# Routing moved between the stages of a two-layer attention and mixture-of-experts kernel, and its blank fill issued in long pieces

### Which function is being tuned?

```python
logits = flat @ router_w.T                          # 2048 tokens x 32 experts
scores = jnp.sqrt(jax.nn.softplus(logits))
_, idx = jax.lax.top_k(scores + expert_bias, 4)
topv = jnp.take_along_axis(scores, idx, axis=1)
topv = topv / (topv.sum(axis=-1, keepdims=True) + 1e-20)
out = sum over experts e of p[:, e] * clamped_swiglu(flat, gate_w[e], up_w[e], down_w[e])   # I = 128, clip at 7
out = out + clamped_swiglu(flat, shared_gate_w, shared_up_w, shared_down_w)
```

### Which lines change?

Four things. In the first attention the fourth chunk (two tiles) is taken out of the slots, so that 12 tiles are routed there, and the last batch, four tiles, at the head of `experts`. In `experts` every tile is turned once (`turn_tile`, `keep_tile` into `xT_all`) for the logits and the shared expert both, where a routed tile was turned twice before; the norm of two chunks comes ahead, the logits and exponent of chunk b+1 come before the ranks of chunk b, and the plan is made one round earlier, ahead of the last weights. In the second layer router and bias are loaded before the down weights, and VectorE waits for them behind its first norms. The fill of `dispatched` is 4 DMAs with pieces of 4,224 bytes, read from the query, key and value weights in SBUF, in place of 128 with pieces of 528 bytes read from zeros; it is issued ahead of the load of the gate and up weights.

```diff
--- before.py
+++ after.py
@@ -254,12 +254,11 @@
 
-    def logit(self, pe, i):
+    def logit(self, pe, i, turned):
 
         q, j = self.tile(i)
-        pe.wait_ge(self.xr_ready, i + 1)
         for c in range(2):
-            mm = pe.matmul(self.p_logit[:, j * E:(j + 1) * E], self.xr[:, i % 2, c, :], self.router[:, c, :],
+            mm = pe.matmul(self.p_logit[:, j * E:(j + 1) * E], turned[:, c, :], self.router[:, c, :],
                            start=(c == 0), stop=(c == 1), skip_group_check=True)
@@ -395,7 +394,7 @@
             for b in range(t // TJ + 1):
-                pool.wait_ge(self.sb["filled"][b], 16 * E)
+                pool.wait_ge(self.sb["filled"][b], 16)
         pool.indirect_dma_start(self.xs_d, bass.IndirectOffsetOnAxis(ap=self.posi[:, t, k:k + 1], axis=0),
@@ -441,7 +440,6 @@
         masks = zT[:, :, :, :].rearrange("p a b n -> p (a b n)")[:, 0:C_AT[-1] - C_KEPT]
-        zero = buf("zero", [P, ROW // 2])
 
@@ -455,7 +453,6 @@
         v_ones, cast, dve_done = sem("v_ones"), sem("cast"), sem("dve_done")
-        zero_ready = sem("zero_ready")
         var0_ready, std0_ready, rstd0_ready = sem("var0_ready"), sem("std0_ready"), sem("rstd0_ready")
@@ -487,12 +484,12 @@
                 for d in ((21, 27, 33, 39) if b < NB - 2 else (21, 27, 32, 33) if b < NB - 1 else (16, 17, 32, 33))]
-        routed = [r.chunk(0, TJ), r.chunk(TJ, TJ), r.chunk(2 * TJ, TJ), r.chunk(3 * TJ, 2)]
-        turn_at = [43, 45, 47, 49, 67, 69, 71, 73, 85, 86, 88, 89, 93, 94]
+        routed = [r.chunk(0, TJ), r.chunk(TJ, TJ), r.chunk(2 * TJ, TJ)]
+        turn_at = [43, 45, 47, 49, 67, 69, 71, 73, 85, 86, 88, 89]
         final_at = [max(y_at[t] for t in range(first, first + n)) + 1 for first, n in r.chunks]
...
         stats_at = [None] + [NU * b - 32 for b in range(1, NB)]
-        SLOTS = range(tile_at[0], turned_at[-1] + 13)
+        SLOTS = range(tile_at[0], max(y_at[-1] + 1, turned_at[-1] + 13))
 
@@ -527,17 +524,15 @@
             r.load(sp)
-
+            sp.wait_ge(w_in, 16)
+            some = wqkv[:, :, :].rearrange("p c n -> p (c n)")[:, 0:TJ * ROW].rearrange("p (e c) -> p e c", e=1)
+            table = r.xs_d[0:E * REG, :].rearrange("(e w p n) c -> w p e (n c)", e=E, w=NB, p=P)
+            for b in range(NB):
+                sp.dma_start(table[b], some.broadcast_to((P, E, TJ * ROW))).then_inc(sb["filled"][b], 16)
             sp.dma_start(sb["Wgu"][:, :, :, :], sb["gate_up_d"].rearrange("(c p) e n -> p c e n", p=P)
                          ).then_inc(sb["wgu_in"], 16)
-            sp.wait_ge(zero_ready, 1)
-            blank = r.xs_d[0:E * REG, :].rearrange("(e w p n) (s c) -> w e p (n s) c", e=E, w=NB, p=P, s=2)
-            none = zero[:, :].rearrange("p (n c) -> p n c", n=1).broadcast_to((P, 2 * TJ, ROW // 2))
             for b in range(NB):
-                for e in range(E):
-                    sp.dma_start(blank[b, e], none).then_inc(sb["filled"][b], 16)
-            for b in range(NB):
-                sp.wait_ge(sb["filled"][b], 16 * E)
+                sp.wait_ge(sb["filled"][b], 16)
 
@@ -545,7 +540,6 @@
             pool.memset(sb["ones_bf"][:, :], 1.0).then_inc(v_ones, 1)
-            pool.memset(zero[:, :], 0.0).then_inc(zero_ready, 1)
             pool.wait_ge(const_in, 32)
@@ -845,7 +839,8 @@
                     bank7_read()
-                    r.logit(pe, i)
+                    pe.wait_ge(r.xr_ready, i + 1)
+                    r.logit(pe, i, r.xr[:, i % 2])
                     if r.tile(i)[1] == r.chunks[r.tile(i)[0]][1] - 1:
@@ -998,7 +993,7 @@
                         batch_rstd(b)
-                for t in [t for t in range(NT - 2) if y_at[t] + 1 == slot]:
+                for t in [t for t in range(NT - TJ) if y_at[t] + 1 == slot]:
                     v.wait_ge(x_added, t + 1)
@@ -1780,15 +1775,29 @@
             pe.wait_ge(r.xn_ready, n + 1)
-            if n >= 2:
-                pe.wait_ge(xT_ready, n - 1)
+            wait(pe, xT_ready, place[n] - 1)
             for c in range(2):
-                mm = pe.transpose(p_T[n % 2][:, c * P:(c + 1) * P], rows[:, n, c * P:(c + 1) * P], ident)
+                mm = pe.transpose(p_T[place[n] % 2][:, c * P:(c + 1) * P], rows[:, n, c * P:(c + 1) * P], ident)
             mm.then_inc(xT_psum, 1)
 
+        def keep_tile(act, n):
+
+            act.wait_ge(xT_psum, place[n] + 1)
+            act.activation(xT_all[:, :, n, :], p_T[place[n] % 2].rearrange("p (c n) -> p c n", c=2), ACT.Copy
+                           ).then_inc(xT_ready, 1)
+
+        def logits(pe, q):
+
+            t, n = r.chunks[q]
+            wait(pe, r.lg_ready, 2 * q)
+            wait(pe, r.rank_ready, q if q == left[0] else q - 1)
+            for j in range(n):
+                pe.wait_ge(xT_ready, place[t + j] + 1)
+                r.logit(pe, r.before(q) + j, xT_all[:, :, t + j, :])
+
         def shared_up(pe, b):
 
-            pe.wait_ge(xT_ready, TJ * b + TJ)
+            pe.wait_ge(xT_ready, max(place[n] for n in range(TJ * b, TJ * b + TJ)) + 1)
             wait(pe, clipped, b)
@@ -1812,21 +1821,22 @@
         ROUNDS = NB + 2
-        PLAN = len(left) + 1
+        PLAN = len(left)
         unsent = range(2 if left[0] else 0, len(r.chunks))
-        firsts = [r.before(q) for q in left]
-
-        def own_tiles(q):
-
-            return range(r.before(q), r.before(q + 1))
+        own = [range(r.chunks[q][0], sum(r.chunks[q])) for q in left]
+        early = [n for n in range(NT) if not any(n in tiles for tiles in own)]
+        turns = [[*early[:TJ], *own[0]]]
+        for b in range(NB):
+            turns.append(own[b + 1] if b + 1 < len(own) else early[TJ * (b + 1):TJ * (b + 2)])
+        place = {n: i for i, n in enumerate(n for tiles in turns for n in tiles)}
 
...
         def _(sp):
-            sp.dma_start(Wd[:, :, :], down_d).then_inc(wd_in, 16)
             if 0 in left:
                 r.load(sp)
+            sp.dma_start(Wd[:, :, :], down_d).then_inc(wd_in, 16)
             sp.wait_ge(plan_ready, 2)
@@ -1859,24 +1869,24 @@
         def _(act):
-            r.deviation(act, left[0])
+            for q in left[:2]:
+                r.deviation(act, q)
+            for n in turns[0]:
+                keep_tile(act, n)
+            r.exponent(act, left[0])
             for b in range(ROUNDS):
-                if b + 1 < len(left):
-                    r.deviation(act, left[b + 1])
-                if b < len(left):
-                    for i in own_tiles(left[b]):
-                        r.evict(act, i)
-                    r.exponent(act, left[b])
-                if 1 <= b <= len(left):
-                    r.take_ranks(act, left[b - 1])
-                if b < NB:
-                    for n in range(TJ * b, TJ * b + TJ):
-                        act.wait_ge(xT_psum, n + 1)
-                        act.activation(xT_all[:, :, n, :], p_T[n % 2].rearrange("p (c n) -> p c n", c=2), ACT.Copy
-                                       ).then_inc(xT_ready, 1)
                 if b < len(left):
...
                     r.root(act, left[b])
+                if b + 1 < len(turns):
+                    for n in turns[b + 1]:
+                        keep_tile(act, n)
+                if b + 1 < len(left):
+                    r.exponent(act, left[b + 1])
+                if b + 2 < len(left):
+                    r.deviation(act, left[b + 2])
+                if b < len(left):
+                    r.take_ranks(act, left[b])
                 if 1 <= b <= NB:
@@ -1893,36 +1903,26 @@
             pe.wait_ge(set_up, 2)
-            if 0 in left:
-                pe.wait_ge(r.in_ready, 32)
+            for n in turns[0]:
+                turn_tile(pe, n)
+            pe.wait_ge(r.in_ready, 32)
+            logits(pe, left[0])
             for b in range(ROUNDS):
...
                     pe.wait_ge(meta_ready, 1)
-                    wait(pe, xT_ready, min(TJ * b, NT))
                     pe.matmul(ps[0:1, 6, 0:P], meta[:, 6:7], ident, start=True, stop=True)
...
                     pe.matmul(ps[:, 6, 3 * P:4 * P], ones[:, :], diag_n[:, :], start=True, stop=True).then_inc(plan_psum, 1)
+                if b + 1 < len(turns):
+                    for n in turns[b + 1]:
+                        turn_tile(pe, n)
+                if b + 1 < len(left):
+                    logits(pe, left[b + 1])
                 if b < len(left):
-                    own = own_tiles(left[b])
-                    for i in range(own[0], own[-1] + 2):
-                        if i <= own[-1]:
-                            if i > 0:
-                                pe.wait_ge(r.xr_ready, i)
-                            if left[b] > 0:
-                                pe.wait_ge(r.lg_ready, 2 * left[b])
-                                wait(pe, r.rank_ready, left[0] + max(b - 1, 0))
-                            r.turn(pe, i)
-                        if i > own[0]:
-                            pe.wait_ge(r.xr_ready, min(i, own[-1]) + 1)
```

(43 more changed lines are left out.)

### What does the profiler show before the change?

How to read it: one execution, slowest core, us unless ns; L and a number is a source line. 1 busy time by engine, 2 the same in 40 slices (tenths; PEclk the granted TensorE clock), 3 DMA queues, 4 the chain that set the end, 5 groups by cost and what they waited for, 6 DMA issues and landing times. The chain is left out here.

```text
span 1424.7 us, 23502 instructions
## 1 busy us (share of the span) xinstructions
PE 1052.9 (74%) x6880; PEld 709.9 (50%) x6880; DVE 769.5 (54%) x2449; ACT 585.7 (41%) x1100; POOL 441.7 (31%) x470
## 2 busy tenths in 40 slices
PE   4798989888736899970659869698662564899960
PEld 2444445444423788860435536356331432788850
DVE  4656455737455566648572633726314565466647
ACT  2464455536631355530416436064342440355530
POOL 1212111443444256651302002020000457266650
PEclk8797776867659999995789989899785566899995
DMA  9999999999743254426000000000011122444426
GB/s 363 208 207 208 209 202 210 216 215 214 168 179 96 83 148 147 149 60 254 1 4 1 1 3 2 3 0 1 3 70 54 61 80 103 123 144 149 147 76 264
DMA packets 188214, 171.92 MB, mean 121 GB/s; under 512 B 14050, under 2 KB 174770, under 8 KB 187580
## 3 DMA queue, kind: packets, MB, share of 16 engines
q1 hardware_dynamic: 172744, 136.43, 39.1%
q0 software_dynamic: 15360, 34.13, 7.1%
HBM read 64.91 MB, written 113.97 MB: 126 GB/s over the span
## 5 line engine op out<-in xcount | busy, mean ns | idle before, releaser
L598 ACT ACTIVATE s_a_sb<-ps 128x1024 f32<-128x1024 f32 x96 | 84.4, 883 | 113.1 <-PE ps L788 112.9
L788 PE MATMUL ps<-qT_a_sb,kT_a_sb 32*128 32x256 f32 (+1 forms) x768 | 121.1, 444 | 8.4 <-ACT kT_a_sb L650 5.1
L1777 POOL DMA_INDIRECT results<-rows_ra_sb,toi_mix_a_sb x96 | 94.1, 980 | 96.1 <-ACT rows_ra_sb L1714 78.3
L1777 POOL DMA_INDIRECT results<-rows_rb_sb,toi_mix_b_sb x96 | 94.7, 986 | 80.1 <-ACT rows_rb_sb L1714 60.6
L1288 ACT ACTIVATE pr_b_sb<-ps 128x1024 f32<-128x1024 f32 x96 | 84.2, 882 | 63.6 <-PE ps L1408 51.6
L556 POOL TENSOR_SCALAR_AFFINE_SELECT s_a_sb<-s_a_sb 128x512 f32<-128x512 f32 x64 | 48.9, 765 | 189.6 <-ACT s_a_sb L598 189.3
L953 DVE TENSOR_TENSOR pr_a_sb<-s_a_sb 128x1024 f32<-128x1024 f32 x64 | 62.0, 968 | 80.7 <-POOL s_a_sb L556 79.9
L788 PEld LDWEIGHTS ps<-qT_a_sb,kT_a_sb 32*128 32x128 f32 x768 | 75.1, 226 | 42.4 <-issue 29.3
L1507 DVE TENSOR_REDUCE nm_b_sb<-ps 128x2 f32<-128x256 f32 (+3 forms) x128 | 94.1, 814 | 1.1 <-PE ps L1383 1.1
L1667 PE MATMUL ps<-Wgu_sb,xT_mix_b_sb 128*128 x384 | 92.6, 385 | 0.0
L1667 PE MATMUL ps<-Wgu_sb,xT_mix_a_sb 128*128 x384 | 91.8, 382 | 0.0
(11 more groups left out here) (371 smaller groups left out, 2411.4 us busy)
## 6 DMA issues: line engine op xcount, KB each, us to landing
dispatched<-zero_a_sb SPq DMA_DIRECT2D x128, 528.0 KB, 9.7
xs_mix_a_sb<-dispatched SPq DMA_DIRECT2D x96, 132.0 KB
xs_mix_b_sb<-dispatched SPq DMA_DIRECT2D x96, 132.0 KB
Wgu_sb<-gate_up SPq DMA_DIRECT2D x1, 8448.0 KB, 25.4
Wd_mix_a_sb<-down SPq DMA_DIRECT2D x1, 4224.0 KB, 14.5
Wd_mix_b_sb<-down SPq DMA_DIRECT2D x1, 4224.0 KB, 12.7
xT_all_mix_a_sb<-results SPq DMA_DIRECT2D x8, 512.0 KB, 6.7
rows_ra_sb<-results SPq DMA_DIRECT2D x8, 512.0 KB, 7.2
```

The lines of the kernel that those rows point to most:

```text
L598: act.activation(s2[:, u % 3, :, 0:w], scores[u % 2][:, :, 0:w], ACT.Square).then_inc(s_read, 1)
L788: mm = pe.matmul(scores[u % 2][:, i, 0:w], kT[r:r + 32, b % 2, chunk, i % 2, mt * P:(mt + 1) * P], qT[r:r + 32, b % 2, chunk, qc * 256 + o ...
L1777: pool.indirect_dma_start(y_d, CLS(ap=toi[:, p % RING, i:i + 1], axis=0), ys[:, p % RING, i, :], None, bounds_check=NRES - 1, oob_is_err=F ...
```

### How long did it take before?

| | before |
|---|---|
| time, median of 3 runs | 1424.43 us (1423.7 to 1424.96) |
| time of the profiled execution | 1426.63 us |
| its span | 1424.7 us |
| its mean granted TensorE clock | 0.814 |
| busy: TensorE matmul, VectorE, ScalarE, GpSimd | 1052.9, 769.5, 585.7, 441.7 us |
| DMA packets, bytes | 188214, 171.92 MB |
| busy in 40.00 us from 420 (first layer, head of the experts): TensorE, VectorE, ScalarE, GpSimd | 27.24, 22.67, 8.49, 21.16 us |
| busy in 20.00 us from 1100 (second layer, head of the experts): the same | 12.88, 11.21, 9.32, 2.88 us |
| last addition of the first attention's output to `X`, by the timeline | starts at 400.47 us |
| last dispatch of the first layer | starts at 446.6 us |

### What happened to the run time?

Faster: a run takes 2.6% less time than it did.

| | before | after |
|---|---|---|
| time, median | 1424.38 us (1423.7 to 1424.96) | 1387.26 us (1384.55 to 1392.21) |
| ratio of the times, 95% interval | | 0.9743 (0.9716 to 0.9771) |
| span of the profiled execution | 1424.7 us | 1385.8 us |
| mean granted TensorE clock | 0.814 | 0.824 |
| DMA packets, bytes | 188214, 171.92 MB | 71541, 171.90 MB |

The change made the kernel 2.6% faster, 37 us where 18 were forecast. The two traces are cut at four points that both have: the memset on GpSimd with which each experts stage begins, and the first turn of a pair's rows on TensorE, with which its pairs begin.

The account below looks back on a forecast made before the run. The second layer's chain of waits, from the bias through batch routing to GpSimd's dispatches, and the first layer's shared expert were taken as limits: 1424.4 - 22 + 4 = about 1406 us, range 1396 to 1417.

Parts of the forecast that it names:

- The wait for the bias: Second layer, between attention and expert pairs: 12.2 us queued behind the down weights; loading router and bias first starts norms some 11 us earlier.
- First positions in the second layer: Second layer's routing: turning all tiles before the logits and interleaving two batches should bring the first positions to about 1100 us.
- Distance of the batches: Second layer's routing: the period falls from 26 to about 22 us, near the 20.3 us that 16 dispatches take.
- Interleaving two batches: Second layer's routing: with turning all tiles before the logits, brings first positions to about 1100 and the period to about 22 us.
- The second layer in sum: Between second attention and expert pairs: third positions at about 1145, last dispatch and pairs 19 to 25 us earlier: -22.
- The first layer: Experts stage some 6 us earlier, but shared projection read at about 440, behind the plan's columns; net +4 us.
- fewer turns: First layer's experts stage: fewer tile turns give back 3 to 4 us.
- The first attention's share: End of first attention: without the fourth chunk's ranks ahead of the last output projections, the last addition comes some 6 us earlier.
- The fill: 528-byte pieces made 4 KB; it ends long before attention, nobody on the path waits: 0, save for what less DMA traffic gives.

### Why was the prediction right about the direction and wrong about the size?

The forecast was 1406 us, 18 us faster; the kernel took 1387.26, 37 faster. What made it faster is the stretch between the second attention and the expert pairs of the second layer, 153.0 us before and 120.6 after. There GpSimd dispatches 64 times, 1.27 us each, and the pairs wait for the last. By kernels that undid or added one part, two causes carry it. Router and bias were loaded ahead of the down weights: in the kernel before, with nothing else changed, that took 11.0 us off the stretch, and the kernel took 1411.03 us. And each tile was turned once, through two buffers, in place of a second time for the logits, tile by tile through one: put back into the new kernel, the second turning added 13.4 us, to 134.0, and the kernel took 1406.94 us, where a kernel without it took 1386.53 on the same chip.

In the traces the kernel became 20.9 us faster than forecast: 10.4 in the second layer's stretch, 6.3 in the first layer up to its first pair, 5.0 where no code changed, less 0.8 at the end.

Point by point:

- **The wait for the bias, 12.2 us, forecast to go and to start the norms some 11 us earlier: right.** The load order alone gave 11.0 us. Norms that no longer wait for router and bias gave 2.0 more, by the starts of the first norm: 13.1 us into the stage before, 2.1 with the load order alone, 0.1 after. Undone in the new kernel, the load order costs only 5.2, since norms and turns now run beside the load. The two numbers belong to different kernels and don't add with the rest.
- **First positions in the second layer, forecast at about 1100 us, 38 us into the stage: missed, and this is the step that failed most.** They came at 1085.8, 31.2 us into the stage. Turning all tiles ahead of the logits and interleaving were given 4 to 5 us there; the new rounds brought 9.4 beside the 13.0 at the start. By the two traces, the turning took 7.3 us of it: through two buffers and ahead of the logits, the way from a chunk's tiles to its logits is 4.9 us where it was 7.6, for both chunks that stand ahead of the first positions; and since a tile is turned once, the evictions of the second turning, 1.9 us, are gone from between the first chunk's exponent and logarithm. The variances' root and norm in their new places took the other 2.2, and with the root moved back ahead of the tiles the first dispatch did come 2.2 us later.
- **Distance of the batches, forecast at 22 us and "near" the 20.3 us of 16 dispatches: missed, and across a threshold.** It was 26 us and became 17.3 to 18.1, so GpSimd never waits, and the dispatches take 81.7 us from first to last where they took 91.7. This gave 10.0 us, where the forecast's -22 leaves 6 to 7 beside the first positions. Any of three edits undone alone brings about 22 us back: the second turning, the shared expert's part ahead of the next turns, or the ranks ahead of the next batch's logits. They cost only 3.8, 3.5 and 0.6 us from the first dispatch to the last, since positions that lie ready absorb most of it.
- **Interleaving two batches, which the forecast named beside the turning as a source of the gain: right for the distance of the batches, wrong for the time.** With ranks and positions put ahead of the next batch's logits the later distances grew to 21.8 and 22.6 us, but the first dispatch came 6.5 us earlier, the stretch was 3.7 us shorter (116.9) and the kernel took 1382.37 us. Nor was it ScalarE's idle wait for the variances, the longest in its round: with the root moved back ahead of the tiles the wait returned at 5.77 us and the stretch grew by 0.9.
- **The second layer in sum, forecast at -22: -32.4.** Of the 10.4 us, 6.9 are the first positions and the rest the time from the first dispatch to the last.
- **The first layer, forecast at +4: -2.3, up to the first pair.** The mechanism was right: TensorE waits 8.43 us for the plan ahead of the first shared projection, and the head grew, but by 6.4 us where 10 were forecast. The projection is read 36.8 us into the stage, where the forecast's 440 us stands some 40 us into it; the 3.6 us that fewer turns give back behind that came as forecast. The first attention's share was forecast at -6 and is 6.0 us by the means of all traces; in the two traces compared it is 8.7. With two tiles put back into its slots, the first pair came 2.4 us later.
- **The fill, forecast at nothing: right as far as the runs can tell.** Its rate doubled, from about 208 to 414 GB/s. Undone in the new kernel, the time was 1392.3 us with an interval that overlaps; a gain of some 3 us is not ruled out.
- **Not forecast: 5.0 us less between the first pair of the first layer and the end of the second attention.** No code changed there. Over all traces this stretch lay between 586.3 and 592.5 us, and its clock differs with it: in the second attention's last third the granted clock was 0.90 before and 0.95 after. Whether the change had a hand in it stays open. The four kernels with the fill in short pieces had 590.5 to 592.5, the seven with long pieces 586.3 to 590.9, but they ran on different chips: on one chip two with short pieces had 592.4 and 592.5 and two with long 590.7 and 590.5, on another the one with short had 590.5 and the one with long 590.9.

The single edits don't add up to the 21.4 us that the load order leaves. Undone one at a time in the new kernel, the second turning costs 13.4, the shared part's place 3.5 and the variance root's 0.9, while undoing the interleaving saves 3.7: 14.1 in sum. The other 7.3 us are left to what was not tried alone, the norms that no longer wait for router and bias among them, or to parts that act only together. And the 13.4 is more than the change saved by it, since that kernel turns both chunks twice ahead of the first positions and the kernel before only the first of them: 9.6 us up to the first dispatch, where the traces of before and after differ by 7.3.

### What carries over to other kernels?

Where one engine hands out work at a fixed price (here 20.3 us a batch), find out on which side of that price the producer's round lies. Well above it, as at 26 us here, the engine waits for the next batch; near it or below, the time to the first item counts for more, and an ordering that brought the first item 6.5 us sooner beat one that kept the rounds below the price (116.9 against 120.6 us here). Count how often a per-item cost stands ahead of the first item, and not once. And take what a piece saved from the traces of before and after as well as from undoing it, since the undone kernel may hold more of the piece than the old one did (9.6 against 7.3 us). The longest idle time in a round is no measure of what its removal brings: two moves of a 5.8 us wait were worth 0.9 and 3.0 us, as the next wait in the queue or the work behind it took it up.

### What did the runs show of the hardware?

- A fill of 69 MB from SBUF to DRAM ran at 190 to 226 GB/s (second to tenth of 40 slices, four traces) in pieces of 528 bytes and 128 DMAs, and at 413 to 415 in pieces of 4,224 bytes and 4 DMAs, all 16 DMA engines busy in both.
- On one chip the kernel before took 1454.26 us at a mean granted clock of 0.805 to 0.816, on the others 30 us less at 0.811 to 0.823. Variants of the kernel after were not slowed on the first: with two tiles put back into the slots the kernel took 1386.53 us there, the kernel after 1387.26. Which stretch is slower was not measured.
- A switch of ScalarE's table costs 1.28 us and no more in these traces: a load at 1067.03 is followed by the exponent at 1068.32. The Trainium skill, ScalarE: Activation LUTs, What ACT_TABLE_LOAD costs, gives 1283 ns for the load and about 1380 ns of drain behind it; the trace agrees with the first and shows no second.
